# A new prologue: own queries as every fourth column of the keys' tokens, masking on GpSimd, a joint normalisation

## The chip, the cores and the metric

One Trainium2 chip, 8 cores, one launch, no exchange between the cores. The metric is device microseconds of the slowest core. Engines: PE (TensorE), DVE (VectorE), ACT (ScalarE), POOL (GpSimd), SP (SyncE, here only a queue that issues DMAs). ScalarE and GpSimd issue DMAs too.

## The reference, cut to what matters

x is 2 x 1024 x 256, in float32. Three blocks are added to it in turn:

```python
x = x + attn(_layernorm(x), ...)          # causal attention, 16 heads of 16, then 8 steps of a recurrence, then FF 256-1024-256
x = x + xattn(_layernorm(x), ctx, ctx)    # cross attention to 77 context rows
x = x + ffn(_layernorm(x), ...)           # 8 binary trees of 255 nodes
# in attn, the part that the change is about:
xn = _ln(x, g_attn, b_attn)
q, k, v = split(xn @ qkv_w + qkv_b)
scores = einsum('bhqd,bhkd->bhqk', q, k) / sqrt(16)
scores = where(causal, -inf, scores)
attn = einsum('bhqk,bhkd->bhqd', softmax(scores), v)
```

## The kernel before, in words

**Split.** Four cores share a batch element. Core j owns the 256 tokens j, j+4, j+8, ... as queries (`own_x`, two blocks of 128) and needs the keys and values of all 1024 tokens (`x_nat`, eight blocks of 128, loaded in four pieces of two blocks). It computes all keys itself. Everything is one program written out by hand: each engine has its queue in program order, and semaphores tie them.

**Prologue (to about 23 us).** The own rows are loaded first, then the pieces. DVE takes each block's moments (`moments`, L636), ACT the root (`deviations`, L423), DVE the reciprocal (`invert`) and the normalised rows (`normalize`). PE turns own rows (L939) and pieces (`turn_keys`, L942) by transposing products, and ACT scales them by `g_attn`, `b_attn` on the way from PSUM into `xn_t` (`scaled_keys`, L428; the last of the four blocks of 128 x 512 is DVE's, L682). `xn_t` has 256 columns for own queries and 1024 for the keys. PE multiplies for Q (L988) and then for the keys (`keys_of`, L951); `keep_warm` (L926) issues products on blank data. A float32 product of one line stands as two instructions in the trace.

**Search (slots 0 to 15).** The softmax needs each query's maximum over its causal keys. Slot j does head j: `search_upper(j)` multiplies the later 128 queries with all keys into banks 6 and 7, `search_lower(j)` the earlier 128 with half of the keys; DVE's `maxima_upper` (L695) and `maxima_lower` (L700) add the causal mask and take the row maximum. `search_upper(j)` waits until head j-1's maximum is out of the banks. Between searches PE does the remaining key products (`KEY_ORDER`), the values (`values_of`, L966) and, from slot 6, the steps.

**Steps.** A quad is four heads; for each of 4 quads there are 8 steps, one for each key block, alternately wide (an early key block, many queries) and late (a late block, few queries). `scores(s)` (L1043) multiplies stacked high and low parts of keys and queries and an extra row that subtracts the maximum; `hide(s)` (L1063) adds the causal mask of the 32 partly hidden queries by a bfloat16 product with an identity; ACT's `weights(s)` (L494) exponentiates into `prob_wide` or `prob_late`; `weigh(s)` (L1073) multiplies with the values, one slot later. Two steps go to a slot: slots 6 to 13 and 15 to 22. `stack_queries` and `stack_keys` on SP fill the stacked operands by DMA, and ACT issues the DMA of the maximum's row (`keep_maxima`, L487). Late scores have one bank and wait for the exponential before them.

**GpSimd** (L332 on) subtracts high parts from copies (`low_queries`, `low_keys`), copies queries apart (`part_queries`), and then, in this order, makes `base` (normalised own rows plus a bias), `ahead2`, `sel`, `wx_step` and, much later, `xk_apart`.

**Later stages**, untouched up to cross attention: output product, recurrence (L1186), FF (L1206, L1213). In cross attention, `cross_max(i)` (L822) and `cross_norm(i)` (L836) run on DVE for tile t = i // 2 and half m = i % 2; `cross_turn`, `cross_weigh` and `cross_product` are PE's. Then come the trees.

## Time and profile before

| | us |
|---|---|
| median of 3 runs (lowest, highest) | 177.0 (176.82, 177.28) |
| the profiled execution | 176.75 |
| its span, core 6, the slowest | 174.9 |
| spans of the cores | 172.0 to 174.9 |

| engine | busy us | share of the span |
|---|---|---|
| PE | 156.5 | 90% |
| DVE | 119.3 | 68% |
| ACT | 93.0 | 53% |
| POOL | 30.1 | 17% |

The shares are means over stages with different limits. PE's 90% contains dummy products and, in the prologue, products at half clock. For one stage, the windows, the timeline and the chain of waits are read, in microseconds from the start of the span.

### The profile page before, as it was taken

To read this page: it belongs to the slowest core of one execution; us is meant where nothing else is said; L and a number is where in the kernel's file an instruction comes from. 1 tells how busy PE (TensorE), PEld (TensorE's weight loads), DVE (VectorE), ACT (ScalarE), POOL (GpSimd) and SP (SyncE) were. 2 spreads that over 40 slices of the span, in tenths; PEclk is the share of its full clock that TensorE was granted. 3 is DMA by queue.
4 is the path that set the end of the run, shared out by engine and by line. 5 is a ranking of instruction groups with operands and counts; after the bars stand their busy time and mean duration, and the time that the engine had idled before them with its cause. 6 is when DMAs were issued, how large, how long until landed. Compare 5 with 4: busy or idle time off the path is not lost.

```text
span 174.8 us, 3154 instructions; the slowest of 8 cores (172.0 to 174.9 us)
## 1 busy us (share of the span) xinstructions
PE 156.5 (90%) x1162; PEld 118.1 (68%) x1167; DVE 119.3 (68%) x285; ACT 93.0 (53%) x187; POOL 30.1 (17%) x41
## 2 busy tenths in 40 slices
PE   7729979999999769997999989999899969999994
PEld 2328535777677448655889965888466635999993
DVE  6886357786878880209477779996859976384772
ACT  2231584736455265772877775687424534375350
POOL 7520029999000000600000003000300000000000
PEclk9975999999999999999999999999999999999999
DMA  5856954856565500003999900000000000000001
GB/s 141 137 187 175 299 207 104 186 131 153 128 149 121 124 1 0 4 0 133 315 279 292 394 36 0 2 0 0 0 0 4 0 4 0 0 2 4 0 0 60
DMA packets 6158, 16.49 MB, mean 94 GB/s; under 512 B 1488, under 2 KB 2304, under 8 KB 5248
## 3 DMA queue, kind: packets, MB, share of 16 engines
q1 hardware_dynamic: 5328, 15.33, 32.3%
q10 hardware_dynamic: 784, 0.95, 1.6%
q8 instruction: 9, 0.15, 0.4%
q0 software_dynamic: 32, 0.02, 0.1%
q14 instruction: 5, 0.04, 0.1%
HBM read 11.26 MB, written 0.26 MB: 66 GB/s over the span
## 4 chain that ended last, share of the span: by engine, by line
PE 70%; DVE 15%; DMA 5%; ACT 4%; issue 2%; ACTq 2%
PE psum L1186 9%; PE psum L1060 6%; DMA wqkv<-in_wqkv 5%; PE psum L1012 5%; PE psum L922 5%; PE psum L1081 5%; PE psum L924 4%; PE psum L923 4%; PE psum L978 4%; PE psum L1206 4%; PE psum L1213 4%; PE psum L961 3%; PE psum L929 3%; PE psum L988 2%; DVE psum L695 2%
## 5 line engine op out<-in xcount | busy, mean ns | idle before, releaser
L695 DVE CUSTOM_DVE_ANT_0 psum<-psum,causal 128x1024 f32<-128x1024 f32 x16 | 19.9, 1243 | 4.7 <-PE psum L1012 4.7
L499 ACT ACTIVATE prob_wide<-psum 128x1024 f32<-128x1024 f32 (+3 forms) x16 | 13.8, 864 | 14.8 <-PE psum L1068 13.3
L929 PE MATMUL psum<-blank 128*128 128x512 bf16 x66 | 18.2, 409 | 1.5 <-DVE minus L632 1.2
L1186 PE MATMUL psum<-state,wx_step 128*128 128x128 f32 x128 | 16.7, 283 | 0.5 <-DVE state L780 0.3
L1186 PEld LDWEIGHTS psum<-state,wx_step 128*128 128x128 f32 x128 | 15.4, 191 | 1.7 <-DVE state L783 1.1
L1060 PE MATMUL psum<-q,k 97*128 97x512 f32 (+7 forms) x64 | 13.5, 326 | 1.8 <-ACT prob_wide L499 1.5
L1060 PEld LDWEIGHTS psum<-q,k 97*128 97x128 f32 x64 | 10.9, 189 | 5.9 <-ACT prob_wide L499 2.7
L700 DVE CUSTOM_DVE_ANT_0 psum<-psum,causal 128x512 f32<-128x512 f32 x16 | 11.5, 717 | 4.9 <-PE psum L1031 4.9
L419 ACT ACT_TABLE_LOAD x10 | 12.8, 1283 | 3.3 <-issue 3.1
L1012 PE MATMUL psum<-k_hi,q_apart 128*128 128x512 f32 x32 | 11.1, 427 | 2.9 <-DVE row_max L695 2.2
L929 PEld LDWEIGHTS psum<-blank 128*128 128x128 bf16 x71 | 7.1, 103 | 8.7 <-issue 2.6
L809 DVE TENSOR_TENSOR wt_lo<-wt,wt_hi 128x1024 fp32r<-128x1024 f32 x8 | 9.6, 1224 | 1.1 <-ACT wt_hi L576 1.0
L922 PE MATMUL psum<-wt_hi,masked_hi 128*128 128x256 f32 x32 | 9.6, 301 | 0.0
L909 DVE SCALAR_TENSOR_TENSOR masked<-psum,silu 128x512 f32<-128x512 f32 x8 | 5.5, 692 | 6.0 <-PE psum L1329 6.0
L922 PE MATMUL psum<-h_hi,wt_hi 128*128 128x256 f32 x32 | 9.2, 287 | 0.3 <-DVE h_lo L864 0.3
L1012 PEld LDWEIGHTS psum<-k_hi,q_apart 128*128 128x128 f32 x32 | 5.1, 188 | 6.4 <-issue 5.5
L613 ACT ACTIVATE masked_hi<-masked 128x512 fp32r<-128x512 f32 x8 | 5.1, 634 | 7.9 <-PE psum L924 6.6
L1081 PE MATMUL psum<-prob_wide,vq 128*32 128x256 f32 (+3 forms) x128 | 8.9, 351 | 0.1
L924 PE MATMUL psum<-h_hi,wt_lo 128*128 128x256 f32 x32 | 8.9, 278 | 0.0
L923 PE MATMUL psum<-h_lo,wt_hi 128*128 128x256 f32 x32 | 8.9, 278 | 0.0
L923 PE MATMUL psum<-wt_lo,masked_hi 128*128 128x256 f32 x32 | 8.9, 278 | 0.0
L924 PE MATMUL psum<-wt_hi,masked_lo 128*128 128x256 f32 x32 | 8.9, 278 | 0.0
(159 smaller groups left out, 362.1 us busy)
## 6 DMA issues: line engine op xcount, KB each, us to landing
wt<-in_wt SPq DMA_DIRECT2D x4, 1024.0 KB, 16.9
k<-k_hi SPq DMA_DIRECT2D x16, 128.0 KB
w<-in_w SPq DMA_DIRECT2D x2, 1024.0 KB, 8.1
wx<-in_wx SPq DMA_DIRECT2D x1, 1024.0 KB, 11.4
q<-q_hi SPq DMA_DIRECT2D x16, 64.0 KB
k<-k_lo SPq DMA_DIRECT2D x8, 128.0 KB
wo<-in_wo SPq DMA_DIRECT2D x1, 768.0 KB, 8.5
x_nat<-in_x_nat ACTq DMA_DIRECT2D x2, 256.0 KB, 7.1
```

The source lines that it names most:

```text
L419: act.activation(unused[:, column:column + 1], eps, function)
L499: act.activation(prob_of(s, q0), scores_of(s, q0), ACT.Exp, scale=SCALE).then_inc(prob_ready, 1)
L695: dve.tensor_tensor_reduce(scores, scores, causal[:], 1.0, LOW, ALU.add, ALU.max, accum_out=row_max[:, j // 4, j % 4, 1:2]).then_inc(upper ...
L700: dve.tensor_tensor_reduce(bank(lower_bank(j)), bank(lower_bank(j)), causal[:, HALF:SEQ], 1.0, LOW, ALU.add, ALU.max, accum_out=row_max[:, ...
L922: pe.matmul(out, rounded(w_hi), rounded(x_hi), start=start, stop=False, skip_group_check=True)
L923: pe.matmul(out, rounded(w_hi), rounded(x_lo), start=False, stop=False, skip_group_check=True)
L924: return pe.matmul(out, rounded(w_lo), rounded(x_hi), start=False, stop=stop, skip_group_check=True)
L929: pe.matmul(bank(at), blank[:, 0:P], blank[:], start=True, stop=True)
L1012: mm = pe.matmul(bank(6 + c), q_apart[:, m, j % HT, P:T], rounded(k_hi[:, m, c * HALF:(c + 1) * HALF]), start=True, stop=True)
L1060: pe.matmul(place[:, i], k2[0:97, 2 * qd + i, kt * P:(kt + 1) * P], q2[0:97, 2 * qd + i, :, q0:T], start=s % 2 == 0 or i == 0, stop=False, ...
L1081: mm = pe.matmul(psum[32 * h:32 * h + 32, 4, q0:T], vq[:, kt, 4 * qd + h], prob_of(s, q0)[:, h // 2, h % 2], start=s % KEYS == 0, stop=s % ...
L1186: mm = pe.matmul(bank(2 + t)[:, m * P:(m + 1) * P], wx_step[:, k, m * P:(m + 1) * P], state[:, n % 2, t, k], start=False, stop=m == KT - 1 ...
```

## The change

Own queries and keys now share their tokens: the host orders each batch element's tokens so that a core's own token comes first in each group of four. Own columns are then every fourth column of `xn_t`, which shrinks to 1024 columns; the own rows are no longer normalised, turned and scaled for Q. They are loaded later and serve only `base` and the residual. ACT normalises pieces 0 and 2, DVE pieces 1 and 3. PE does the first key product ahead of Q, Q in two halves in two banks, and the other keys and values one slot later. The mask of the steps is no longer added by PE: GpSimd multiplies the bits of 32 columns of each of 4 blocks of probabilities by 1 or 0, as 32-bit integers in place, behind `wx_step`, and `weigh` waits for that (`prob_hidden`). `xk_apart` moves from GpSimd to DVE. Late scores alternate between two banks from step 23 on. In cross attention tile 0 is normalised in one go for both halves, after `cross_max(3)`. The number of dummy products changes.

```diff
@@ SP and ACT queues
-            sp.dma_start(own_x[:], a["own_x"]).then_inc(own_in, 16)
             sp.dma_start(x_nat[:, 0:2], a["x_nat"][:, 0:2]).then_inc(xk_in[0], 16)
             sp.dma_start(x_nat[:, 4:6], a["x_nat"][:, 4:6]).then_inc(xk_in[2], 16)
             sp.dma_start(wqkv[:, 1], a["wqkv"][:, 1]).then_inc(w_in[1], 16)
+            sp.dma_start(causal[:, HALF:SEQ], a["causal"]).then_inc(causal_in, 16)
+            sp.dma_start(own_x[:], a["own_x"]).then_inc(own_in, 16)
+            sp.dma_start(wqkv[:, 2], a["wqkv"][:, 2]).then_inc(w_in[2], 16)
             sp.wait_ge(xk_in[3], 16)
-            sp.dma_start(causal[:, HALF:SEQ], a["causal"]).then_inc(causal_in, 16)
-            sp.dma_start(wqkv[:, 2], a["wqkv"][:, 2]).then_inc(w_in[2], 16)
+            sp.wait_ge(w_in[0], 16)
...
+            act.dma_start(x_nat[:, 6:8], a["x_nat"][:, 6:8]).then_inc(xk_in[3], 16)
             act.dma_start(vec[:], a["vec"]).then_inc(vec_in, 16)
-            act.dma_start(x_nat[:, 6:8], a["x_nat"][:, 6:8]).then_inc(xk_in[3], 16)
@@ GpSimd
+            def hide(s):
+                qd, kt, q0 = step_of(s)
+                pool.wait_ge(prob_ready, s + 1)
+                strips = prob_of(s, q0)[:, :, :, 0:STRIP].rearrange("p a e n -> p (a e) n").bitcast(I32)
+                pool.tensor_tensor(strips, strips, seen[:].to_broadcast([P, 4, STRIP]), ALU.mult).then_inc(prob_hidden, 1)
+            for s in range(STEPS):
+                hide(s)
@@ ACT, prologue
+            def normal_keys(p):
+                act.wait_ge(n1_rs, INVERTED[p] + 1)
+                for kt in (2 * p, 2 * p + 1):
+                    act.activation(x_nat[:, kt], x_nat[:, kt], ACT.Identity, bias=offset[:, kt:kt + 1],
+                                   scale=rs[:, NT + kt:NT + kt + 1]).then_inc(n1_done_act, 1)
...
             deviations(0)
+            deviations(1)
+            normal_keys(0)
+            deviations(2)
             act.wait_ge(vec_in, 16)
+            scaled_keys(0, 0)
             deviations(3)
+            normal_keys(2)
             scaled_keys(0, 1)
             scaled_keys(1, 0)
+            act.wait_ge(n1_mom, KEYS + NT)
+            act.activation(sd_own[:], mom[:, 0:NT, 1], ACT.Sqrt, bias=eps).then_inc(n1_sd, 1)
             high_keys(0)
             high_keys(1)
@@ DVE, prologue
             statistics(0)
+            statistics(1)
+            invert(0)
+            statistics(2)
+            invert(1)
+            normal_keys(1)
+            statistics(3)
+            invert(2)
+            invert(3)
+            normal_keys(3)
+            dve.wait_ge(own_in, 16)
+            for t in range(NT):
+                moments(t, own_x[:, t], KEYS + t)
+            dve.wait_ge(n1_turned, 4)
...
+            dve.tensor_scalar(xn_t[:, 1, HALF:SEQ], bank(7), v_("g_attn", 1), v_("b_attn", 1), ALU.mult, ALU.add)\
+                .then_inc(xn_more, 1)
@@ PE
-            keep_warm(14, 5)
+            keep_warm(18, 5)
...
+            def queries_of(m):
+                if m == 0:
+                    pe.wait_ge(w_in[0], 16)
+                    pe.wait_ge(xn_ready, 3)
+                    pe.wait_ge(xn_more, 1)
+                for k in range(KT):
+                    mm = pe.matmul(bank(1 - m)[:, 0:T], wqkv[:, 0, k, m * P:(m + 1) * P], xn_t[:, k, 0:SEQ:SHARE],
+                                   start=k == 0, stop=k == KT - 1)
+                mm.then_inc(q_ps, 1)
             turn_keys(0)
+            keep_warm(3, 5)
             turn_keys(1)
+            keep_warm(1, 5)
+            keys_of(0, 0)
             turn_keys(2)
-            keys_of(0, 0)
             turn_keys(3)
             keys_of(0, 1)
+            queries_of(0)
             keys_of(1, 0)
             keys_of(1, 1)
@@ scores, weigh
-                if s >= AFTER_SEARCH and s % 2 == 0:
+                if s >= AFTER_SEARCH:
                     pe.wait_ge(prob_ready, s - 3)
...
-                pe.wait_ge(prob_ready, s + 1)
+                pe.wait_ge(prob_hidden, s + 1)
@@ slots
-                if j < 4:
-                    keys_of(2 + j // 2, j % 2)
-                for i in {2: (0,), 3: (1,), 4: (2, 3), 5: (4, 5), 6: (6,), 7: (7,)}.get(j, ()):
+                if j == 0:
+                    queries_of(1)
+                elif j < 5:
+                    keys_of(2 + (j - 1) // 2, (j - 1) % 2)
+                for i in {3: (0,), 4: (1,), 5: (2, 3), 6: (4, 5), 7: (6, 7)}.get(j, ()):
@@ cross attention, DVE order
             cross_max(2)
-            cross_norm(0)
             cross_max(3)
-            cross_norm(1)
-            cross_norm(2)
+            cross_norm(0, 0, 0, 2)
+            cross_norm(1, 1, 0, 1)
+            cross_norm(2, 1, 1, 2)
             cross_res(0)
-            cross_norm(3)
             cross_res(1)
@@ host
+        inside = np.array([j] + [r for r in range(SHARE) if r != j])
+        token = (SHARE * np.arange(SEQ // SHARE)[:, None] + inside).reshape(-1)
+        x = f["x"][b][token]
```

## Rows read from the trace of the kernel before

**Rows 1.** Cores of the run: span and mean granted TensorE clock.

```profile
...
core 2: 172.0 us, clock 1.000
...
core 6: 174.9 us, clock 0.980
...
```

**Rows 2.** Windows, core 6: length, busy (instructions) by engine, PEclk, DMA share, GB/s.

```profile
...
11.00:12.00 1.00, 0.00 (x0) 0.00 (x0) 0.55 (x4) 0.76 (x3) 0.31 (x2) 0.62 0.19 72
...
18.00:19.00 1.00, 1.00 (x5) 0.60 (x4) 0.00 (x0) 0.82 (x2) 0.00 (x0) 0.97 0.99 292
...
```

**Rows 3.** Timeline, core 6, prologue: start, us, engine, line, instruction, [idle before].

```profile
...
3.59 0.43 DVE L637 BATCH_NORM_STATS2 stats<-own_x 128x6 f32<-128x256 f32 x1 [0.24 <-DMA own_x<-in_own_x]
...
4.06 0.18 DVE L639 BATCH_NORM_AGGREGATE mom<-stats 128x2 f32<-128x6 f32 x1
...
9.14 0.73 DVE L647 TENSOR_SCALAR x_nat<-x_nat,mom,rs 128x256 f32<-128x256 f32 x2
...
10.38 1.02 ACT L465 ACTIVATE xn_t<-psum,vec 128x256 f32<-128x256 f32 x2 [2.06 <-DMA vec<-in_vec]
...
12.27 3.78 PE L988 MATMUL psum<-xn_t,wqkv 128*128 128x256 f32 x8 [3.58 <-DMA wqkv<-in_wqkv]
...
19.65 0.78 ACT L431 ACTIVATE xn_t<-psum,vec 128x512 f32<-128x512 f32 x1 [0.83 <-PE psum L946]
...
```

**Rows 4.** Timeline, core 2, PE.

```profile
...
20.28 0.70 PE L1012 MATMUL psum<-k_hi,q_apart 128*128 128x512 f32 x2 [0.64 <-ACT k_hi L438]
...
```

**Rows 5.** Chain that ended last, core 6: start us, us, what.

```profile
...
2.61 9.62 DMA wqkv<-in_wqkv
...
23.33 0.71 PE psum L1012 x2
...
25.50 0.73 PE psum L1012 x2
...
32.76 0.47 PE psum L1012 x2
...
43.48 0.66 PE psum L1012 x2
...
59.72 0.70 PE psum L1012 x2
...
77.98 0.47 PE psum L1081 x8
...
```

**Rows 6.** DMA issues (KB each, median us to landing); waits of SP.

```profile
...
x_nat<-in_x_nat ACTq DMA_DIRECT2D x2, 256.0 KB, 7.2
...
SPq L291 <- DMA x_nat<-in_x_nat: 9.2, 1, 9.2
...
```

**Rows 7.** Timeline, core 6, GpSimd.

```profile
...
31.75 2.56 POOL L361 TENSOR_TENSOR k_lo<-k_lo,k_hi 128x512 f32<-128x512 f32 x2
...
37.11 2.45 POOL L385 TENSOR_SCALAR base<-own_x,mom,rs_own 128x256 f32<-128x256 f32 x2
...
42.48 1.50 POOL L394 TENSOR_SCALAR wx_step<-wo 128x512 f32<-128x512 f32 x1
...
```

**Rows 8.** Groups by line, GpSimd: count, busy us, mean ns, idle before.

```profile
...
L407 POOL TENSOR_TENSOR ahead<-res,rows 128x256 f32<-128x256 f32 x2 | 1.4, 725 | 16.9 <-DVE xh L752 16.9
...
```

**Rows 9.** Timeline, core 6, PE in slot 11.

```profile
...
52.11 0.29 PE L1068 MATMUL psum<-strip_b,ident_b 128*128 128x64 bf16 x3
...
52.33 0.64 PE L1081 MATMUL psum<-prob_wide,vq 128*32 128x256 f32 x8
...
```

**Rows 10.** Timeline, core 6, weight loads of PE after the search.

```profile
...
74.29 0.30 PEld L1060 LDWEIGHTS psum<-q,k 97*128 97x128 f32 x2 [0.37 <-ACT prob_late L499]
...
```

**Rows 11.** Timeline, core 6, VectorE in cross attention.

```profile
...
137.32 0.44 DVE L840 STREAM_TRANSPOSE parted<-psum 128x256 f32<-128x256 f32 x1
...
138.92 0.41 DVE L840 STREAM_TRANSPOSE parted<-psum 128x256 f32<-128x256 f32 x1
...
143.91 0.42 DVE L858 TENSOR_TENSOR res<-psum,ahead 128x256 f32<-128x256 f32 x1 [0.79 <-PE psum L1281]
...
```

More of the change, by code:

```diff
@@ L16 @@
 BF16 = mybir.dt.bfloat16
+I32 = mybir.dt.int32
 ALU = mybir.AluOpType
@@ L100, in layer @@
         rs_own = sb("rs_own", [P, NT])
+        offset = sb("offset", [P, KEYS])
         b1_scaled = sb("b1_scaled", [P, KT])
@@ L251, in scores_of @@
                 return psum[:, at:at + 2, 0:2 * (T - q0)].rearrange("p a (e n) -> p a e n", e=2)
-            return bank(2)[:, 0:4 * (T - q0)].rearrange("p (a e n) -> p a e n", a=2, e=2)
+            at = 3 if s >= AFTER_SEARCH and s % 4 == 3 else 2
+            return bank(at)[:, 0:4 * (T - q0)].rearrange("p (a e n) -> p a e n", a=2, e=2)
         def prob_of(s, q0):
@@ L394, in _ @@
             pool.tensor_scalar(wx_step[:], wo3[:, 2], DT * DT, None, ALU.mult).then_inc(wx_scaled, 1)
-            pool.wait_ge(xk_kept, KT)
-            for h in range(4):
-                pool.tensor_scalar(xk_apart[:, :, h], xk[:], v_("hmask", h), None, ALU.mult).then_inc(xk_set, 1)
+            pool.wait_ge(wx_scaled, 1)
+            pool.wait_ge(masks_set, 2)
+            def hide(s):
[5 more added lines that the diff above has]
+                hide(s)
             pool.wait_ge(rows_added, 1)
@@ L727, in _ @@
             for qd in range(QUADS - 1):
+                if qd == 2:
+                    dve.wait_ge(xk_kept, KT)
+                    for h in range(4):
+                        dve.tensor_scalar(xk_apart[:, :, h], xk[:], v_("hmask", h), None, ALU.mult).then_inc(xk_set, 1)
                 dve.wait_ge(o_kept, qd + 1)
@@ L956, in keys_of @@
                     pe.wait_ge(w_in[1], 16)
-                if n < 2 and c == 0:
-                    pe.wait_ge(xn_ready, 3 + k)
-                elif n < 2:
-                    pe.wait_ge((xn_ready, xn_more)[k], (5, 1)[k])
+                if n == 0:
+                    pe.wait_ge(xn_ready, 1 + k)
+                if n == 3:
+                    pe.wait_ge(q_whole, 4)
                 mm = pe.matmul(bank(KEY_BANK[i]), wqkv[:, 1, k, m * P:(m + 1) * P],
-                               xn_t[:, k, T + c * HALF:T + (c + 1) * HALF], start=k == 0, stop=k == KT - 1)
+                               xn_t[:, k, c * HALF:(c + 1) * HALF], start=k == 0, stop=k == KT - 1)
                 if k == KT - 1:
@@ L1059, in scores @@
                 for i in range(2):
[L1060 to L1070 removed]
+                    mm = pe.matmul(place[:, i], k2[0:97, 2 * qd + i, kt * P:(kt + 1) * P], q2[0:97, 2 * qd + i, :, q0:T],
+                                   start=s % 2 == 0 or i == 0, stop=s % 2 == 0 or i == 1, skip_group_check=True)
                 mm.then_inc(st_ps, 1)
@@ L1109, in _ @@
                     scores(s)
-                for s in steps:
-                    hide(s)
                 if j == HEADS:
```

203 lines of the change are left out of this document (82 added, 121 removed).

## The prediction

> **What bounds the kernel now.** I read the spans of the cores first [rows 1]: core 6 takes 174.9 us, core 2 only 172.0, at granted clocks of 0.98 and 1.00. One-microsecond windows say where they part: on core 6 the granted clock is at 0.50 (1.2 GHz) from inside 11 to 12 us until about 18 us [rows 2], after PE had stood idle for 3.58 us waiting for the weights of Q [rows 3]; core 2's mean over its whole span is 1.000 (2.4 GHz) [rows 1], so it never fell. The first upper search starts at 20.28 us on core 2 [rows 4] and at 23.33 on core 6 [rows 5]. That is 3.05 us, and the spans differ by 2.9: what the prologue gains or loses goes through to the end almost whole. The reader is to see in the chain of waits [rows 5] that until 12.2 us the end hangs on a DMA of weights, and from then on mostly on PE. The rest of the sum is made on core 6, the slowest, against the profiled execution's 176.75 us: span 174.9 and 1.85 us around it. The median of the runs shown, 177.0, is 0.25 us higher.
>
> Next come the searches. Two upper searches in a row are 2.17 us apart when PE has little else (23.33 to 25.50 [rows 5]): the scores go into one pair of banks, VectorE takes their maximum, and only then may PE write them again. Head 0 to 15 takes 59.72 - 23.33 = 36.4 us against 15 x 2.17 = 32.6, so 3.8 us are PE slots fuller than the round trip.
>
> **The prologue, step by step** (full clock throughout). Own rows no longer come first. Piece 0 takes their place in SP's queue and lands when they did, so its statistics start near 3.6 us [rows 3]. The two pieces in ACT's queue took 7.2 us on average [rows 6], and SP, which had issued its first four by 2.6, waited 9.2 for the later [rows 6]: it landed near 11.8, 9.7 after its issue, the earlier one near 5.9 (2 x 7.2 less 9.7, after its issue at 1.2). Piece 1 keeps that place, and piece 3, now ahead of vec, moves from 11.8 to about 9.5. VectorE needs 1.1 us for the statistics of a piece (twice 0.43 and 0.18, overlapping a little) and 0.73 to normalise one [rows 3]. Statistics of pieces 1, 2 and 3 then end near 7.1, 8.6 and 10.8, with a reciprocal and an offset between, and piece 1 is normalised by 9.6; ScalarE, with 0.5 us for 256 columns [rows 3], has piece 0 ready at 8.5. PE turns piece 0 and piece 1 by 10.1, with dummy products between; after that it waits for the first scaled block. The vec load is now behind piece 3: I take 10.4, where it was seen before [rows 3]. ScalarE scales block (0,0) till 11.2, takes the roots of piece 3, normalises piece 2 till 12.5 and scales (0,1) till 13.3, at 0.78 us a block [rows 3]. PE turns pieces 2 and 3 by 13.4. Own rows land near 13, their statistics (1.1) come in VectorE's queue ahead of xn_more, which ends near 14.9: that added wait holds Q and, behind it on PE, two key products. Q's first half (four passes of 0.216) and two key products (0.86 each) end at 17.5, ScalarE rounds keys by 18.2. The first upper search starts at **18.3, a gain of 5.0**. VectorE's casts into q_apart lie beside the key products. The own rows' root, which ScalarE takes after the blocks, and SP's second wait, for Q's weights, hold up base, wo3 and the rest only; GpSimd asks for these some 20 us later, so they cost 0.
>
> Q now reads every fourth column of xn_t. No row has a strided moving operand. I bound it by nothing and by a doubling of a first half, 0 to 0.86 us, and take 0, since every read of the rows is paced by columns alone. The Trainium skill (SBUF — State Buffer, "Door 1: The DMA port swizzle") says that four fp32 can be stepped over for free within SBUF's lines; by it the term is 0.
>
> **Slots 0 to 4.** Queries take slot 0, keys slots 1 to 4, values 3 to 7. Slots 0 to 2 are at the round trip, 3 at 2.4: 8.9 us against 32.76 - 23.33 = 9.4 [rows 5]. **Gain 0.5.**
>
> **Slots 4 to 8: a new wait.** Masking leaves PE and goes to GpSimd, 32 in-place passes of 128 columns between the exponential and the weighing, all behind base, ahead2, sel and wx_step in GpSimd's queue. In the kernel before, its last k_lo (the second of 2.56 us from 31.75) ends at 34.31 and wx_step at 43.98 [rows 7], 9.67 us of unbroken work that nobody awaited. The last keys now come in slot 4: product done 1.3 us after upper(4) starts, ScalarE 1.3, GpSimd 1.3, so 4.0. Then 9.7 and one pass. A two-input instruction there takes 0.725 us for 256 columns [rows 8] and 1.28 for 512 (2.56 for two [rows 7]), so 2.2 ns a column and 0.17 fixed: 0.44 for a pass. No row has an integer multiply or runs of 32 columns; I bound a pass by 0.28 (the slope alone) and by 1.22, the dearest shape there is (base, 2.45 for two [rows 7]), and take 0.44 as the same instruction. So prob_hidden 1 comes 4.0 + 9.7 + 0.4 = 14.1 us after upper(4), and the second pass at 14.6. PE reaches weigh(0) otherwise after 11.3 (slots of 2.5, 2.4, 3.4 with one value product more, 2.9 into slot 7). It waits some 2.8 us, and queued behind weigh(0) on PE is upper(8), for which VectorE stands idle. The maxima's row, whose DMA ScalarE issues only after the fourth key and the table load, delays scores(0) by 1 to 2 us; this falls inside the same 2.8. Upper(8) comes 15.0 us after upper(4), against 43.48 - 32.76 = 10.7 [rows 5]. **Loss 4.3.** Were the passes ahead of wx_step, the maxima's DMA would be last instead, and the loss 3.0 (1.5 of PE work and 1.5 of DMA).
>
> **Slots 8 to 15.** The hiding products held PE 0.22 us a slot (52.11 to 52.33 [rows 9]). Without them a slot fits under the round trip: 7 x 2.17 = 15.3 against 59.72 - 43.48 = 16.2. **Gain 0.9.** GpSimd needs 0.9 of 2.17 us.
>
> **After the search.** PE waited 0.37 us for the late exponential in each of three slots [rows 10]; late scores now have two banks and an exponential starts once its own scores stand. ScalarE becomes the bound, 1.3 us for a pair of exponentials where slots took 1.8. With the same start of slot 15, ScalarE walks from the context's copies, which it leaves 0.4 us early, through eight exponentials of 0.27 to 1.02 us, 1.3 a pair, and a copy of 0.4, and ends 1.4 us early; the last pass puts 0.5 back behind it. **Gain 0.9**, from the 78.4 at which weighing ends [rows 5]. The four xk_apart passes move to VectorE, which stands idle there: 0.
>
> Against GpSimd for the pass speaks a rule of the Trainium skill (GPSIMD Engine Reference, "4.1 Engine selection"): two-input elementwise work belongs on VectorE, about twice as fast. By it VectorE would take the 32 passes at an estimated 0.22 us, two to a slot, 7 us in all, on the engine of the round trip; I count nothing for it.
>
> **Cross attention.** A norm takes 1.6 us (137.32 to 138.92 [rows 11]). Norm(0) leaves its place before cross_max(3), which then starts when its scores stand and ends near 136.4 instead of 137.3. The joint norm has one transpose of 512 columns (0.7, from 0.44 for 256), one reciprocal and the rest as before: 2.65, till 139.1. Norms (1) and (2) follow without a gap till 142.3, since PE turns and weighs the last two early; before, a residual stood between the last two. The last product follows at once, and the last residual, at 143.91 before [rows 11], comes at 143.4. Both of tile 0's products now wait for the joint norm, which VectorE doesn't feel, as it has norms to do. **Gain 0.5.**
>
> Sum: -5.0 - 0.5 + 4.3 - 0.9 - 0.9 - 0.5 = -3.5, so 176.75 - 3.5 = **173.2 us**. The stages between attention and cross attention do not change.
>
> **Rivals.** (a) The pass is dear. From the start of GpSimd's 32 passes, near 40.9 us of the new kernel, the forecast has 34.4 us until weighing ends (75.3). At 1.22 us a pass they need 39 and end attention near 79.8, 4.5 later: 177.8, slower than before. It decides from about 1.0 us a pass. For it: 1.22 for 256 columns [rows 7] and an operation without a row. Against: the plain shapes [rows 7, 8]. (b) The clock still falls. PE's longest idle stretch in my walk is 1.5 us instead of 3.58, with work between; but there are eight cores, and the slowest counts. At 0.50 from 12.5 us on, the turns, keys and Q take twice their 4.3 us, less 0.8 of slack: 3.5 more, 176.7, within 0.3%. (c) GpSimd is not late: if its queue runs empty earlier than the rows say, the maxima's DMA is last, the loss of 4.3 is 3.0, and the time 171.9. Against it stands the unbroken 9.67 us [rows 7]. (d) The loads collide: causal, own_x and the values' weights are issued together and share the rings with vec and Q's weights. Two microseconds more on vec or own_x give 175.2; the late landings of [rows 6] speak for it. (e) The prologue is no faster because it hangs on loads that the order doesn't change: then only the rest counts, +1.5, 178.3; against it, 3.78 us of Q products at half clock ahead of the keys [rows 3] that go in any case.
>
> **How the numbers follow.** Forecast 0.55; (a) 0.09; (b) 0.10; (c) 0.10; (d) 0.13; (e) 0.03. The range takes in (b), (c) and (d): it ends 0.1 above (b), at 176.8, and begins at 170.8, 1.1 below (c), where a pass of 0.28 and loads that land a microsecond sooner would put it; beyond it lie (a), (e) and some unseen case, under 0.2. A measurement tells 0.3% (0.5 us) from no change. Faster: 0.55 + 0.10 + 0.13 and 0.02 of (b), 0.80; same: 0.07 of (b) and a little, 0.08; slower: (a), (e) and the rest, 0.12.
>
> **What would show it.** The first upper search near 18.3 us, with a granted clock of 1.00 before it; if it is 0.50, (b). GpSimd busy without a gap up to the first pass, and PE idle 2 to 3 us before weigh(0), released by GpSimd; if idle time is under 1 us, (c). Passes of about 0.44 us; above 1.0, (a). Slots 8 to 15 at 2.17 us. ScalarE nearly without gaps in the last eight exponentials. The forecast is wrong if some stage that is told to be unchanged moves by over 1 us.

## The result, and the profile after

The changed kernel is slower. Four executions took 181.37 (the profiled one), 178.97, 178.86 and 178.73 us, beside 176.1 to 177.3 for six of the kernel before on the same chip: a ratio of 1.015 (95% interval 1.011 to 1.020). Over all six executions of the changed kernel the median is 180.2 us. The forecast was 173.2 us, faster. In some executions of every kernel here the cores of one die or of both run at a lower granted clock and take some 7 us longer, as in two of these six (185.3 and 186.0 us), and such cores are left out of every mean span below.

Cores of the run after, span and mean granted clock, to be read beside [rows 1]:

```profile
...
core 0: 179.6 us, clock 0.962
...
core 2: 174.7 us, clock 1.000
...
core 6: 174.6 us, clock 1.000
core 7: 179.6 us, clock 0.962
...
```

Core 2 kept the clock of 1.000 in both runs and went from 172.0 to 174.7 us. Cores 0 and 7 are 5 us behind it. So there are two questions: why every core lost 2.7, and why two lost more.

The start of VectorE's maximum for each upper search splits every core's span. Means over the eight cores of the profiled execution, in us (worked out from the timelines; start of head 0, then the stretches up to heads 4, 8 and 15, then to the end of the span):

| kernel | head 0 | 0 to 4 | 4 to 8 | 8 to 15 | rest | span |
|---|---|---|---|---|---|---|
| before | 22.80 | 9.35 | 10.75 | 16.28 | 114.56 | 173.7 |
| after | 23.58 | 9.19 | 15.70 | 15.81 | 112.45 | 176.7 |
| difference | +0.8 | -0.2 | +5.0 | -0.5 | -2.1 | +3.0 |
| forecast | -5.0 | -0.5 | +4.3 | -0.9 | -1.4 | -3.5 |

The median core has 14.99 for heads 4 to 8, +4.2; two cores make the mean 0.7 more. Head 0 here is VectorE's maximum, which starts 0.7 us behind the first upper search on PE. The timeline of core 2 after, where the clock never fell:

```profile
...
8.74 0.43 DVE L653 BATCH_NORM_STATS2 stats<-x_nat 128x6 f32<-128x256 f32 x1 [2.50 <-DMA x_nat<-in_x_nat]
...
9.83 0.13 DVE L665 RECIPROCAL rs<-sd 128x2 f32<-128x2 f32 x1
...
10.19 1.09 ACT L443 ACTIVATE x_nat<-x_nat,offset,rs 128x256 f32<-128x256 f32 x2
...
11.43 0.63 PE L964 MATMUL psum<-ident,x_nat 128*128 128x128 f32 x4 [3.73 <-ACT x_nat L443]
...
13.03 0.78 ACT L449 ACTIVATE xn_t<-psum,vec 128x512 f32<-128x512 f32 x1 [1.46 <-PE psum L964]
...
17.11 2.02 PE L1010 MATMUL psum<-xn_t,wqkv 128*128 128x256 f32 x4
...
21.72 0.70 PE L1038 MATMUL psum<-k_hi,q_apart 128*128 128x512 f32 x2 [0.53 <-ACT k_hi L456]
...
33.64 1.28 ACT L430 ACT_TABLE_LOAD   x1
...
33.70 1.27 POOL L364 TENSOR_TENSOR k_lo<-k_lo,k_hi 128x512 f32<-128x512 f32 x1 [3.32 <-ACT k_lo L456]
...
35.32 1.44 ACTq L507 DMA_DIRECT2D q<-max_rows  x1
...
37.90 0.87 PE L1087 MATMUL psum<-q,k 97*128 97x512 f32 x4 [1.49 <-DMA q<-max_rows]
...
43.13 1.50 POOL L397 TENSOR_SCALAR wx_step<-wo 128x512 f32<-128x512 f32 x1
...
44.72 0.45 POOL L406 TENSOR_TENSOR prob_wide<-prob_wide,seen 128x128 int32<-128x128 int32 x1
...
45.23 0.64 PE L1099 MATMUL psum<-prob_wide,vq 128*32 128x256 f32 x8 [1.38 <-POOL prob_wide L406]
...
```

The reader is to see three places. Piece 1 of x is there at 8.74 only, and PE has idled 3.73 us when its first turn starts at 11.43. Four products of Q take 2.02 us. And PE stands twice in the middle: 1.49 us ahead of the first scores (37.90), for a DMA issued at 35.32 behind the table load, and 1.38 ahead of weigh(0) (45.23), for GpSimd's first pass, which starts when wx_step ends.

The first place has a second half. ScalarE has taken piece 0's root at 6.28, but its reciprocal stands behind piece 1's statistics in VectorE's queue and starts at 9.83, and ScalarE normalises the piece from 10.19. So the order of that queue ties piece 0's turn to piece 1's landing. On all eight cores the first turn starts 2.7 us after piece 1's statistics. No run moved the reciprocal ahead, so it isn't shown whether that would shorten the path or only PE's idle time.

The chain that ended last, core 0 after (start, us, what), has the same places, beside [rows 5]:

```profile
...
1.18 8.04 DMA x_nat<-in_x_nat
...
19.17 2.02 PE psum L1010 x4
...
37.37 3.91 DMA q<-max_rows
41.32 1.49 PE psum L1087 x4
42.81 3.57 PE psum L998 x8
...
```

What core 0 adds is the clock. Its windows (columns as in [rows 2]) and two of PE's rows:

```profile
...
9.00:10.00 1.00, 0.00 (x0) 0.00 (x0) 0.72 (x3) 0.00 (x0) 0.32 (x1) 0.92 1.17 375
10.00:11.00 1.00, 0.00 (x0) 0.00 (x0) 0.93 (x5) 0.55 (x2) 0.00 (x0) 0.50 0.76 254
...
16.00:17.00 1.00, 1.00 (x2) 0.36 (x3) 0.98 (x3) 1.00 (x3) 0.00 (x0) 0.67 1.03 406
17.00:18.00 1.00, 1.00 (x9) 0.86 (x8) 0.77 (x4) 0.44 (x2) 0.00 (x0) 1.00 1.11 406
...
40.00:41.00 1.00, 0.00 (x0) 0.00 (x0) 0.00 (x0) 0.00 (x0) 1.00 (x1) 0.78 0.37 82
41.00:42.00 1.00, 0.68 (x2) 0.59 (x3) 0.00 (x0) 0.00 (x0) 1.00 (x2) 0.50 0.90 193
...
46.00:47.00 1.00, 1.00 (x3) 0.75 (x3) 0.15 (x1) 0.58 (x1) 0.92 (x2) 0.50 0.41 100
47.00:48.00 1.00, 1.00 (x6) 0.87 (x5) 0.97 (x3) 0.02 (x1) 0.62 (x2) 0.81 0.95 201
...
```

```profile
...
41.32 1.49 PE L1087 MATMUL psum<-q,k 97*128 97x512 f32 x4 [2.86 <-DMA q<-max_rows]
...
42.62 3.76 PE L998 MATMUL psum<-wqkv,xn_t 128*128 128x256 f32 x8
...
```

PE had idled from 8 us on; the granted clock was at 0.50 (1.2 GHz) from 10 until inside 16 to 17, with work on PE from 12 on. It happened again at 41, after 2.86 us of idle time: eight value products took 3.76 us where core 2 needs 1.97. Heads 4 to 8 took 17.8 us there and 15.0 on core 2. Core 7 has the same two falls. That is the 2.8 us by which the slowest core is late in the middle; another 2.0 it brings from the prologue.

### The profile page after: what moved, and what is told of

Its sections match the earlier page's. It is cut to its first block, busy times and chain, and to the rows that moved or that the text cites. A ratio compares the mean times of both kernels' runs of the same rounds, so it can differ in the third digit from the quotient of the medians.

```text
span 179.6 us, 3085 instructions; the slowest of 8 cores (174.6 to 179.6 us)
## 1 busy us (share of the span) xinstructions
PE 159.7 (89%) x1119; PEld 117.3 (65%) x1119; DVE 117.5 (65%) x281; ACT 93.8 (52%) x188; POOL 41.6 (23%) x68
## 4 chain that ended last, share of the span: by engine, by line
PE 66%; DVE 15%; ACT 7%; DMA 7%; issue 3%; ACTq 1%; POOL 1%
PE psum L1203 9%; PE psum L1087 5%; PE psum L1038 5%; PE psum L947 5%; DMA x_nat<-in_x_nat 4%; PE psum L949 4%; PE psum L948 4%; PE psum L1099 4%; PE psum L1223 4%; PE psum L1230 4%; PE psum L998 3%; PE psum L979 3%; PE psum L954 3%; ACT prob_wide L515 3%; DMA q<-max_rows 2%
## 5 line engine op out<-in xcount | busy, mean ns | idle before, releaser
L954 PE MATMUL psum<-blank 128*128 128x512 bf16 x75 | 22.3, 435 | 1.2 <-DVE minus L648 1.2
L1087 PEld LDWEIGHTS psum<-q,k 97*128 97x128 f32 x64 | 11.6, 199 | 7.6 <-DMA q<-max_rows 3.3
L1203 PEld LDWEIGHTS psum<-state,wx_step 128*128 128x128 f32 x128 | 15.4, 191 | 1.7 <-DVE state L804 1.1
L954 PEld LDWEIGHTS psum<-blank 128*128 128x128 bf16 x75 | 7.9, 109 | 9.8 <-issue 4.0
L406 POOL TENSOR_TENSOR prob_wide<-prob_wide,seen 128x128 int32<-128x128 int32 x16 | 7.4, 460 | 22.3 <-ACT prob_wide L515 22.2
L998 PE MATMUL psum<-wqkv,xn_t 128*128 128x256 f32 x32 | 9.6, 449 | 0.0
```

What stands on the lines that cost most here:

```text
L954: pe.matmul(bank(at), blank[:, 0:P], blank[:], start=True, stop=True)
L998: mm = pe.matmul(pair_of_blocks(VALUE_BANK[n])[:, t], xn_t[:, k, at:at + P], wqkv[:, 2, k], start=k == 0, stop=k == KT - 1)
L1087: mm = pe.matmul(place[:, i], k2[0:97, 2 * qd + i, kt * P:(kt + 1) * P], q2[0:97, 2 * qd + i, :, q0:T], start=s % 2 == 0 or i == 0, stop=s ...
L1203: mm = pe.matmul(bank(2 + t)[:, m * P:(m + 1) * P], wx_step[:, k, m * P:(m + 1) * P], state[:, n % 2, t, k], start=False, stop=m == KT - 1 ...
```

## The experiments

Runs came in four groups, each on one chip with the kernel before beside it. In the group of e5, e7, e8 and e9 the last stage takes 2 us longer (114.5) in every kernel, with a granted clock of 0.87 between 120 and 140 us (e9, core 2) where the changed kernel had 1.00, so their gains are read from the stages. Stage means as above, the mean span over all executions, and that of the kernel before in the same group:

| kernel | head 0 | 4 to 8 | 8 to 15 | rest | mean span (cores) | before | ratio (95%) |
|---|---|---|---|---|---|---|---|
| after_again | 23.61 | 15.01 | 15.69 | 112.43 | 176.1 (30) | 173.5 | - |
| e1_plain_q | 22.93 | 14.99 | 15.80 | 112.46 | 175.3 (26) | 173.3 | 1.012 (1.004 to 1.020) |
| e2_late_loads | 24.31 | 16.20 | 15.68 | - | 176.6 (28) | 173.3 | - |
| e3_piece1_sp | 22.96 | 15.00 | 15.69 | - | 176.0 (34) | 173.3 | 1.025 (1.015 to 1.035) |
| e4_warm_wait | 23.86 | 15.00 | 15.69 | 112.48 | 176.1 (28) | 173.3 | - |
| e5_warm_start | 22.53 | 14.99 | 15.70 | 114.50 | 177.5 (32) | 175.3 | 1.013 (1.008 to 1.017) |
| e7_passes_first | 23.94 | 13.45 | 15.70 | 114.44 | 176.9 (40) | 175.3 | 1.008 (1.004 to 1.012) |
| e8_maxima_first | 24.26 | 15.31 | 15.99 | 114.47 | 178.9 (32) | 175.3 | 1.019 (1.016 to 1.022) |
| e9_both_first | 23.96 | 12.89 | 15.69 | 114.52 | 175.9 (80) | 175.3 | 1.002 (0.999 to 1.004) |
| e10_masks_on_pe | 24.16 | 13.89 | 16.26 | 112.92 | 176.5 (30) | 173.5 | - |
| e11_runs_of_32 | 22.74 | 15.76 | 15.69 | - | 175.0 (32) | 173.5 | - |
| e12_x_alone | 22.05 | 15.02 | 15.69 | 112.44 | 174.7 (74) | 173.5 | 1.008 (1.003 to 1.014) |
| e13_all_mended | 20.28 | 12.82 | 15.70 | 112.40 | 170.7 (38) | 173.5 | 0.979 (0.976 to 0.981) |
| e14_joint_norm_alone | 22.86 | 10.74 | 16.27 | 113.71 | 172.6 (70) | 173.5 | 0.996 (0.994 to 0.997) |
| e15_mended_masks_pe | 20.66 | 13.07 | 16.27 | 112.94 | 172.2 (58) | 173.5 | 0.993 (0.989 to 0.997) |

Heads 0 to 4 take 9.19 in all of them, 9.10 where Q's products are short, 9.35 in e14. The changed kernel's own mean span in the result is 176.2 (44 cores). A dash stands where too few comparable executions came. The start of head 0 varies from run to run by some 0.5 us in the mean, with the loads and with how many cores lose the clock.

**The changed kernel once more** 

> The changed kernel itself, so that the next three can be compared with it on one chip: 1.3 to 2.0% slower than the kernel before.

Its mean span is 176.1 us, that of the kernel before 173.5 (88 cores): 1.5% more, as before. In this execution one core (44.98 - 38.47 = 6.5 us from head 6 to head 7, elsewhere 4.6 to 5.0) was late in the middle by 0.2 us in all.

**The strided operand.**

```diff
-xn_t[:, k, 0:SEQ:SHARE],
+xn_t[:, k, 0:T],
```

> The changed kernel, but Q's products read 256 neighbouring columns of xn_t instead of every fourth one; so it computes the queries of other tokens. Theory: the stride is what makes each product of Q last 0.45 us (after the change) instead of 0.22 (before). Without it the first half is 0.9 us shorter on the path, so the first upper search starts 0.9 us earlier on every core (near 21.6 on core 2, where the changed kernel has 22.46), slot 0 falls from 2.27 to 2.17 us, and the time by 0.9 to 1.0 us. Rival: the products are long for another reason (a clock that is still low, banks that are shared); then they stay at 0.45 us and the time does not move.

Core 2, timeline of PE:

```profile
...
16.87 1.10 PE L1010 MATMUL psum<-xn_t,wqkv 128*128 128x256 f32 x4
...
```

1.10 us for four products instead of 2.02. Head 0 starts at 21.29 on core 2 instead of 22.46, slot 0 falls to 2.17, and the mean span is 175.3 instead of 176.2. The theory held. A mended kernel needs no plain columns, only runs:

```diff
-token = (SHARE * np.arange(SEQ // SHARE)[:, None] + inside).reshape(-1)
+token = (P * np.arange(KEYS)[:, None, None] + inside[None, :, None] + SHARE * np.arange(STRIP)).reshape(-1)
...
-xn_t[:, k, 0:SEQ:SHARE],
+xn_t[:, k].rearrange("p (t n) -> p t n", n=P)[:, :, 0:STRIP],
```

> The changed kernel with the tokens of each block of 128 in another order: the core's own 32 first, then the others, so that Q reads eight runs of 32 neighbouring columns instead of every fourth column. The masks and own rows are laid out to match. Theory: what costs is the stride between single fp32 elements; a run of 32 is read like 256 neighbours. Then a product of Q takes 0.22 us instead of 0.45, the first upper search comes 0.9 us sooner, slot 0 takes 2.17 us, and the time falls by 0.7 to 1.0 us, as with plain columns. Rival: any operand that isn't one run pays; then the products stay at 0.45 and nothing moves.

Core 1, timeline of PE:

```profile
...
17.20 1.10 PE L1010 MATMUL psum<-xn_t,wqkv 128*128 128x256 f32 x4
...
```

Again 1.10: eight runs of 32 columns read like one of 256. Head 0 came 0.9 us sooner (22.74 against 23.61 in its group), and the mean span is 175.0 against 176.1.

**The loads.** First the two that the change newly issues early go back behind piece 3:

```diff
-sp.dma_start(causal[:, HALF:SEQ], a["causal"]).then_inc(causal_in, 16)
 sp.dma_start(own_x[:], a["own_x"]).then_inc(own_in, 16)
-sp.dma_start(wqkv[:, 2], a["wqkv"][:, 2]).then_inc(w_in[2], 16)
 sp.wait_ge(xk_in[3], 16)
+sp.dma_start(causal[:, HALF:SEQ], a["causal"]).then_inc(causal_in, 16)
+sp.dma_start(wqkv[:, 2], a["wqkv"][:, 2]).then_inc(w_in[2], 16)
```

> The changed kernel, but the causal table and the values' weights (512 KB) are issued only after piece 3 has landed, as in the kernel before. Theory of colliding loads: they hold back vec, own rows and Q's weights; then vec lands 1 to 2 us sooner (10.9 to 12.5 now), the first scaled block starts a little above 11 us, and the time falls by 1 to 2 us. Rival, which I hold the likelier: what is late is piece 1, which lands at 8.2 to 9.2 us and is issued ahead of both loads; then it lands no sooner, vec gains under 1 us, and the time falls by 0 to 0.7 us.

Piece 1's statistics start at 8.4 to 9.2 us and vec lands at 11.3 to 12.2, as before the edit (8.2 to 9.3, 11.0 to 12.5). No gain; those two loads are not what holds piece 1. Then pieces 1 and 2 change queues:

```diff
-sp.dma_start(x_nat[:, 4:6], a["x_nat"][:, 4:6]).then_inc(xk_in[2], 16)
+sp.dma_start(x_nat[:, 2:4], a["x_nat"][:, 2:4]).then_inc(xk_in[1], 16)
...
-act.dma_start(x_nat[:, 2:4], a["x_nat"][:, 2:4]).then_inc(xk_in[1], 16)
+act.dma_start(x_nat[:, 4:6], a["x_nat"][:, 4:6]).then_inc(xk_in[2], 16)
```

> The changed kernel, but piece 1 of x is second in SyncE's queue and piece 2 second in ScalarE's: the two change places, same bytes. Theory: a load lands late because of its queue and place there (the second load of SyncE's queue was there by 6.7 us in the kernel before, the second of ScalarE's at 8.5 on core 0). Then statistics of piece 1 start near 6.5 instead of 8.7 to 9.3 us, PE's first turn near 9.5 instead of 11.4 to 11.9, and the idle time before it falls from 4 to about 2 us; the first scaled block then waits for vec (10.9 to 12.5), so the first upper search comes 0.5 to 1.5 us sooner and the time falls by as much. Rival: all loads of the start share one rate and end together; then piece 1 lands after 8 us all the same and nothing moves.

Core 3, timeline of VectorE:

```profile
...
8.93 0.43 DVE L653 BATCH_NORM_STATS2 stats<-x_nat 128x6 f32<-128x256 f32 x1 [2.91 <-DMA x_nat<-in_x_nat]
...
```

Piece 1 is there at 7.7 to 8.9, 0.4 us sooner in the mean, not at 6.5. The theory of queue and place missed; what gain there is (0.6 at head 0, 0.3 in the mean span) is near what one run differs from the next. Its ratio rests on three executions, in two of which a single core (178.8 and 179.7 us) sets the time. By the Trainium skill (DMA: Bandwidth & Descriptors, "Issuing engines are not separate DMA queues") all DMAs run on the same 16 engines and interleave, whichever engine issued them. The trace agrees: the other queue gained 0.4 us of the 2.2 expected. So the next edit takes bytes away:

```diff
+sp.wait_ge(xk_in[1], 16)
 sp.dma_start(wqkv[:, 1], a["wqkv"][:, 1]).then_inc(w_in[1], 16)
-sp.dma_start(causal[:, HALF:SEQ], a["causal"]).then_inc(causal_in, 16)
 sp.dma_start(own_x[:], a["own_x"]).then_inc(own_in, 16)
+sp.dma_start(wqkv[:, 0], a["wqkv"][:, 0]).then_inc(w_in[0], 16)
+sp.dma_start(causal[:, HALF:SEQ], a["causal"]).then_inc(causal_in, 16)
...
-act.dma_start(wqkv[:, 0], a["wqkv"][:, 0]).then_inc(w_in[0], 16)
```

> The changed kernel, but all weights, the own rows and the causal table are issued by SyncE only when piece 1 has landed; until then only ident, the four pieces of x, vec and the strip are under way. Theory: all loads under way share the 16 DMA engines, which are busy without a gap from 2 to 10 us; 256 KB of keys' weights and 256 KB of Q's weights, besides own rows, causal and the values' weights, are what holds piece 1 back to 8.2 to 9.2 us. Then piece 1 lands at 6.5 to 7.5 us and vec before 10, PE's first turn comes 1 to 1.5 us sooner, and the keys' weights still arrive before 13 us; own rows and Q's weights may become last, near 15 us. The time falls by 0.5 to 1.5 us. Rival: a load has a time of its own whatever else is under way; piece 1 still lands after 8 us and the later weights make it slower by 1 us or more.

Core 1, timeline of VectorE and PE:

```profile
...
7.22 0.43 DVE L654 BATCH_NORM_STATS2 stats<-x_nat 128x6 f32<-128x256 f32 x1 [1.14 <-DMA x_nat<-in_x_nat]
...
9.91 0.63 PE L965 MATMUL psum<-ident,x_nat 128*128 128x128 f32 x4 [1.72 <-ACT x_nat L444]
...
```

Piece 1 is there at 7.2 to 8.4 and vec at 8.2 to 9.4; head 0 comes 1.6 us sooner, and the mean span is 174.7 against 176.1. The direction held; piece 1 came later than the 6.5 to 7.5 expected, so the loads held back are a part of what it waits for, not all. The 1.6 us are two things. On the five cores whose granted clock stayed at 1.00 head 0 starts at 21.5 in the mean, where the one such core of the changed kernel in this group has 22.35, so the loads themselves gave 0.8. The rest is that the clock fell on three cores instead of seven.

**The clock at the start.**

```diff
-keep_warm(18, 5)
+keep_warm(34, 5)
```

> The changed kernel with 34 instead of 18 dummy products at the start, so that PE works until about 11.3 us, when piece 0 is ready to be turned. Theory: in six of eight cores the granted clock falls to 0.50 in the 4 us of idle time ahead of the first turn, and it costs them some 1.5 us (first upper search at 23.3 to 24.5 where cores 2 and 6 have 22.4). With the dummies all cores start the first upper search near 22.4 to 22.9, the mean over the cores falls by 1.0 to 1.3 us, and the spread between cores shrinks. Rival: dummies don't count or only shift the fall to a later idle stretch of the prologue; then the first upper searches stay where they are.

Core 0, timeline of PE:

```profile
...
1.18 10.06 PE L954 MATMUL psum<-blank 128*128 128x512 bf16 x34 [1.18 <-DVE minus L648]
11.11 0.63 PE L964 MATMUL psum<-ident,x_nat 128*128 128x128 f32 x4
...
```

The eight cores start head 0 within 22.15 and 22.92, where after had 22.4 to 24.5. On no core did the clock fall between 8 and 20 us. The mean moved by 1.05 against the result's execution, and by 1.4 to 1.7 against e7, e8 and e9 of its own group (23.94 to 24.26), which have the changed kernel's prologue. The idle time itself costs the early cores nothing, since the load is late anyway; the clock that falls in it costs the others.

**The middle.** Three edits, of which the third is the first two together. e7 takes base, its sum, ahead2, sel and wx_step from ahead of the passes and puts them between:

```diff
 for s in range(STEPS):
     hide(s)
+    if s in (3, 5):
+        t = (s - 3) // 2
+        pool.wait_ge(own_rs, 1)
+        pool.tensor_scalar(base[:, t], own_x[:, t], mom[:, t, 0:1], rs_own[:, t:t + 1], ALU.subtract, ALU.mult)
...
+    if s == 13:
+        pool.wait_ge(wo3_in, 16)
+        pool.tensor_scalar(wx_step[:], wo3[:, 2], DT * DT, None, ALU.mult).then_inc(wx_scaled, 1)
```

e8 changes ScalarE's queue, where the loop over slots then begins its own with slot 8:

```diff
+keep_maxima(0)
 load_table(ACT.Exp, 1)
...
-if j % 4 == 0 and 4 <= j < HEADS:
+if j % 4 == 0 and 8 <= j < HEADS:
     keep_maxima(j // 4 - 1)
```

> The changed kernel, but the six instructions for base, ahead2, sel and wx_step no longer stand in GpSimd's queue ahead of the 32 masking passes: they are put singly between the pairs of passes, from the fourth pass on. Theory: in slots 4 to 8 two waits stand one behind the other on PE, 1.5 to 1.9 us for the maxima's row ahead of the first scores and 1.4 to 1.8 us for the first masking pass, which is late only because of that queue. The second one goes, so head 4 to head 8 takes 13.4 to 13.6 us on core 2 instead of 15.0, and the time falls by about 1.5 us. Rival (the pass itself is dear, 0.45 us and 2.0 us behind the exponential): the wait is not smaller, and slots grow because other work of GpSimd now delays the passes.

> The changed kernel, but ScalarE copies the first maxima's row and issues its DMA ahead of the table load for the exponential. The row then leaves 1.3 to 1.4 us sooner. Theory: the wait ahead of the first scores falls from 1.5 to 1.9 us to 0.0 to 0.5, but the first masking pass still comes when GpSimd's queue is empty (44.7 us on core 2), so the wait in slot 7 grows by as much: head 4 to head 8 stays at 14.7 to 15.0 us on core 2 and the time falls by 0 to 0.4 us. A fall of the clock in the first wait should not be seen, but may come in the second, now 3 us long. Rival (both waits are independent): head 4 to head 8 falls by 1.4 us.

> The last two edits together (passes ahead of GpSimd's other work, maxima's row ahead of the table load). Theory: both waits go, head 4 to head 8 takes 12.0 to 12.4 us on core 2 instead of 15.0, the clock falls on no core there, and the time is 2.8 to 3.1 us below that of the changed kernel, near 176. Rival: something else is last right behind them (the keys' stack DMAs or the values' copies on ScalarE); then head 4 to head 8 stays above 13 us.

Core 2 in each, first scores and weigh(0). With the passes first:

```profile
...
39.83 0.87 PE L1090 MATMUL psum<-q,k 97*128 97x512 f32 x4 [1.46 <-DMA q<-max_rows]
...
45.72 0.16 PEld L1102 LDWEIGHTS psum<-prob_wide,vq 128*32 128x32 f32 x8 [0.35 <-POOL prob_late L392]
...
```

With the maxima first, and its windows:

```profile
...
39.44 0.84 PE L1089 MATMUL psum<-q,k 97*128 97x512 f32 x4 [0.87 <-ACT vq L471]
...
47.39 1.08 PE L1101 MATMUL psum<-prob_wide,vq 128*32 128x256 f32 x8 [2.02 <-POOL prob_wide L406]
...
```

```profile
...
46.00:47.00 1.00, 0.00 (x0) 0.00 (x0) 0.17 (x2) 0.00 (x0) 0.92 (x2) 1.00 0.49 123
...
48.00:49.00 1.00, 1.00 (x17) 0.71 (x9) 0.00 (x0) 0.00 (x0) 0.57 (x2) 0.50 1.02 225
...
```

With both:

```profile
...
38.46 0.84 PE L1092 MATMUL psum<-q,k 97*128 97x512 f32 x4 [0.88 <-ACT vq L474]
...
44.32 0.64 PE L1104 MATMUL psum<-prob_wide,vq 128*32 128x256 f32 x8
...
```

e7 took away 1.55 us, as expected: the wait for the row stays (1.46), that for the pass is 0.35 on the weight loads. e8 took nothing: the first wait fell to 0.87, the second grew to 2.02. The clock fell on four of its cores (head 4 to 8 in 15.4 to 16.0 instead of 15.0), behind 2 us of idle time. e9 took 2.1, all eight cores alike (12.87 to 12.91), and 12.89 was left, 0.5 more than I expected. The row named there is ScalarE's copy of the values, 0.88; the rest is PE's work.

```diff
 if s == 0:
+    pe.wait_ge(k_whole, 4)
+    keep_warm(8, 2)
```

> The changed kernel with eight dummy products (128x512, 0.22 us each at full clock) on PE ahead of the first scores, where it waits for the DMA of the maxima's row. Theory: cores 0 and 7 set the time because PE idles 2.9 us there and its granted clock then falls to 0.50 until slot 8, which makes slots 6 and 7 3 us longer than on core 2. With dummy products the clock stays at 1.00, slots 4 to 8 take 11.5 to 12 us more alike on all cores, and the slowest core falls by 2 to 3 us, to 177 or 178. Rival: the cores differ because their DMA of the row lands later, the clock only follows; then the slowest core stays near 180, or gets longer by the dummies (0.2 us).

Core 0, timeline of PE:

```profile
...
38.58 1.90 PE L954 MATMUL psum<-blank 128*128 128x512 bf16 x8
...
47.53 0.64 PE L1102 MATMUL psum<-prob_wide,vq 128*32 128x256 f32 x8 [1.31 <-POOL prob_wide L406]
...
```

All eight cores take 14.98 to 15.02 for heads 4 to 8, and the dummies cost nothing. But the changed kernel's second execution had nearly that without them, and the dummies were not put to the test. On cores 0 and 7 of the result's execution the first scores start 4.0 us after the row's DMA was issued (37.37 to 41.32 on core 0), on the other six 2.4 to 2.6 (35.32 to 37.90 on core 2). In e4 it is 2.5 to 2.7 on all eight: no core had the long wait.

The traces do say what comes first. On core 0 the granted clock was at 1.00 until 40 us, when the row was already 2.6 us under way, so the late DMA comes first and the clock follows. The late row alone costs nothing, since the second wait shrinks by as much: cores 4 and 5 of e11 waited 2.60 and 2.69 us, kept their clock, and took 15.0. Where the clock fell behind such a wait, heads 4 to 8 took 16.6 to 18.2 (two cores after, three in e2, three in e11). Why the row is late on some cores stays open. Elsewhere more than 0.3 us were lost in this stretch by four cores in e8 and one in e10, and by none in e1, e3, e4, e7, e9 and e12.

**The masks.** e10 puts them back on PE (the function hide and its constants as before, st_ps counted there, weigh waiting for prob_ready):

> The changed kernel with the masking back on PE, as in the kernel before (a product that adds the mask ahead of the exponential), and GpSimd's 32 passes gone; all else is as changed. Theory: the second wait of slots 4 to 8 (1.4 to 1.8 us, for the first pass) goes and head 4 to head 8 takes 13.4 to 13.8 us on core 2 instead of 15.0; slots 8 to 15 go back to 16.2 us from 15.7 (0.22 us of masking products a slot); the last pass's 0.5 us goes after the search. Together 1.3 to 1.8 us faster than the changed kernel. Rival (moving the masks off PE is a net gain): the same or slower.

On the median core heads 4 to 8 fell by 1.3 us to 13.69 and heads 8 to 15 rose by 0.57, as expected; the rest rose by 0.49, where I had counted 0.5 the other way. The net of these is a gain of a quarter of a microsecond, and the mean span is 176.5 against 176.1: my expectation missed, the masks on PE are no remedy.

**All mends at once**: e7, e8, e11, e12 and 28 dummies at the start, then the same with the masks on PE.

> The changed kernel with five mends at once: own tokens first in each block of 128 (Q reads runs of 32 columns), weights issued only after piece 1 has landed, masking passes ahead of GpSimd's other work, maxima's row ahead of the table load, 28 instead of 18 dummy products at the start. Theory: what cost the change its gain is the strided read (0.9 us), piece 1 held back by other loads and the clock that falls meanwhile (1.5 and up to 1), and the two waits of slots 4 to 8 (2.1). If these add up, the mean over cores falls by 4.5 to 5 us from 176.1, the first upper search starts at 20 to 21 us, head 4 to head 8 takes 12.9, and the time is 1.0 to 1.5% below the kernel before (174 to 175.5 us). Rival: the mends overlap (each frees a wait behind which another stands); then it ends within 0.5% of the kernel before.

> The kernel with the same mends but with the masking on PE, as in the kernel before, and GpSimd's other work in its old place (nobody awaits it now). Theory: once GpSimd is not late, the passes take 0.22 us a slot off PE and PE is what slots 4 to 15 wait for; with the masks on PE head 8 to head 15 takes 16.2 us instead of 15.6, head 4 to head 8 about 13.2 instead of 12.9, and the time is 0.5 to 1.0 us above that of the mended kernel with GpSimd's passes. Rival: the passes bring nothing even when in time, since each delays a weighing and the last one lies behind the last exponential; then both are equal.

Cores of e13:

```profile
...
core 0: 170.1 us, clock 1.000
...
core 2: 171.1 us, clock 1.000
...
```

172.9 us median against 176.5 before, 2.1% faster, more than expected. All cores of the profiled execution keep a clock of 0.999 or more, and the mean span is 170.7 us against 173.5 before and 176.1 after. The mends add up: head 0 gains 3.3 us on after, heads 4 to 8 gain 2.9 in the mean. With the masks on PE the mean span is 172.2, so the passes are worth 1.4 us once they are in time. By stages it is 0.25 in heads 4 to 8, 0.57 in 8 to 15 and 0.54 in the rest. The start of head 0, which the edit doesn't touch, differs by another 0.4 in the profiled executions.

**The end alone**, in the kernel before:

```diff
-cross_norm(0)
 cross_max(3)
-cross_norm(1)
-cross_norm(2)
+cross_norm(0, 0, 0, 2)
+cross_norm(1, 1, 0, 1)
+cross_norm(2, 1, 1, 2)
 cross_res(0)
-cross_norm(3)
 cross_res(1)
```

PE's order there (turns ahead of weighings, one dummy product more) is the changed kernel's too.

> The kernel before with the cross attention's end alone as changed: all four maxima first, one joint normalisation for tile 0, then tile 1's two. Theory (the term of 0.5 us in the forecast; the changed kernel gained 0.9 between leaving attention and the result on core 2): the last residual starts 0.5 to 0.9 us earlier and the time falls by 0.5 to 0.9 us, 0.3 to 0.5%. Rival: in the changed kernel the gain came from elsewhere in that stretch (GpSimd or ScalarE being free sooner); then it is under 0.3 us here.

The rest fell by 0.85 us (114.56 to 113.71) and the mean span is 172.6 against 173.5. The theory held.

## Why the prediction was wrong, by its own steps

**The prologue, -5.0: the step that failed.** Head 0 came 0.8 us later in the mean. First, "piece 1 keeps that place" near 5.9 us. I had worked that out from the mean of two issues (7.2, [rows 6]) and from the later one, on core 6, where nothing waited for piece 1. The trace of before had the landing itself on three other cores, here core 0:

```profile
...
8.51 0.43 DVE L637 BATCH_NORM_STATS2 stats<-x_nat 128x6 f32<-128x256 f32 x1 [0.65 <-DMA x_nat<-in_x_nat]
...
```

8.51 us, with 0.65 of idle time that a DMA ended. By this row piece 1 can't be normalised before 10, and PE turns at 11, not at 8.5. Before, own rows and Q filled that time; after, nothing does. Piece 0, now in SyncE's first place, also came at 4.4 to 5.1, where the own rows had been there at 3.6 to 4.6. e12 shows that the loads beside piece 1 are a part of the cause.

Second, the stride taken as 0. It is 0.23 us a product (2.02 against 1.10 for four), 0.9 on the path, just beyond the bound of 0 to 0.86, and 0.1 more for the second half in slot 0. The Trainium skill (SBUF — State Buffer, "Door 1: The DMA port swizzle") has it that a stride of four fp32 is free; here the measurement differs and decides. The same passage says that each access in a new 16-byte line pays, which is what a stride of four fp32 does at every element.

Third, the clock: rival (b) named it at 0.10, from an idle stretch that my walk made 1.5 us long. It was 2.9 to 4.8, and six of eight cores fell. e5 prices it at 1.0 to 1.7 in the mean. "Full clock throughout" also made up about half of the forecast gain of 5.0: core 6 had been 3.05 us behind core 2 [rows 4, 5], 0.6 of it by the load of Q's weights (Q at 12.27 and 11.63) and the rest by the clock.

Core 2, whose clock fell neither before nor after, shows the other two alone. Its first upper search was at 20.28 [rows 4], the forecast had 18.3, and it came at 21.72, 3.4 later than forecast. Of these, 2.2 stand ahead of Q, which starts at 17.11 where the forecast's sum has 14.9. The other 1.2 are Q's first half, 2.02 us instead of 0.86: 0.9 for the stride, and 0.2 since four plain products take 1.10.

Rival (e), a prologue that hangs on loads, comes nearest with its 178.3 us and was held at 0.03. Rival (d), at 0.13, named vec and the own rows; on core 2 the first scaled block waited for PE's turn and not for vec (13.03).

**Slots 0 to 4, -0.5**: -0.2, since slot 0 holds Q's strided second half (2.27 instead of 2.17) and slot 3 takes 2.57.

**Slots 4 to 8, +4.3**: +4.2 on the median core. A pass is

```profile
...
L406 POOL TENSOR_TENSOR prob_wide<-prob_wide,seen 128x128 int32<-128x128 int32 x16 | 7.4, 460 | 22.3 <-ACT prob_wide L515 22.2
...
```

so 0.46 against the 0.44 taken; rival (a) is out. GpSimd worked without a gap from the last k_lo (33.70 on core 2) up to the first pass, 9.75 us behind its end against the 9.67 taken, so rival (c) is out. That the wait for the maxima's row "falls inside the same 2.8" was the right sum: the two waits are 1.49 and 1.38, and e7 to e9 show them in series. What the forecast lacked is that a wait in the middle can cost the clock too: 2.8 us on the slowest core, where the maxima's row was late.

**Slots 8 to 15, -0.9**: -0.6. e10 and e15 give the masking products' price as 0.57. **After the search, -0.9, and cross attention, -0.5**: together -2.1. The joint normalisation was mis-sized: 0.85 by e14. Its rows on core 6, beside [rows 11]:

```profile
...
136.95 0.71 DVE L861 STREAM_TRANSPOSE parted<-psum 128x512 f32<-128x512 f32 x1
...
139.40 0.41 DVE L861 STREAM_TRANSPOSE parted<-psum 128x256 f32<-128x256 f32 x1
...
143.51 0.40 DVE L884 TENSOR_TENSOR res<-psum,ahead 128x256 f32<-128x256 f32 x1
...
```

The transpose took 0.71 and the first norm 2.45 us (136.95 to 139.40) against the 0.7 and 2.65 reckoned. From there to the last residual it took 4.11 us (to 143.51) against 4.3. These two are the missing 0.35. Of the other 1.3 us, 0.5 is the masks' (e10), where the forecast had a loss of 0.5 for the last pass; the rest, the second bank for late scores and the four passes moved to VectorE, wasn't tried apart.

The rule that the prediction weighed, VectorE rather than GpSimd for two-input elementwise work (the Trainium skill, GPSIMD Engine Reference, "4.1 Engine selection"), isn't tested here. The masking paid on GpSimd by 1.4 us against PE (e13 against e15), and no run has it on VectorE.

## What to carry to other kernels

Look for the row in which the load itself ended somebody's wait, on every core, before a landing is worked out from means; where work that filled the time until a load is moved away, the load becomes the bound. Before a pass goes onto a quiet engine's queue, ask what stands in that queue ahead of it: here its order cost 1.6 us and the move itself gained 1.4. Count each new idle stretch of PE twice, once for its length and once for the clock on the slowest core, and where a forecast starts from a core whose clock had fallen, count what the clock gives back as a term of its own.
